# Query columns in another order, three stacking DMAs for twelve, one DMA for the maxima, one K copy for both passes

### What does this kernel compute?

```python
xn = layernorm(x)
q = rope((xn @ Wq + bq).reshape(B, T, 16, 16).transpose(0, 2, 1, 3))
k = rope(xn @ Wk + bk)                     # one head for all queries
v = xn @ Wv + bv
att = softmax(where(causal, einsum('bhqd,bkd->bhqk', q, k) / 4, -inf))
x = x + einsum('bhqk,bkd->bhqd', att, v).transpose(0, 2, 1, 3).reshape(B, T, C) @ Wo + bo
xn = layernorm(x)
scores = xn @ Wr + br                      # the top 2 of 8 experts
w = softmax(where(top2, scores, -inf))
x = x + sum_e w[e] * (gelu(xn @ W1[e] + b1[e]) @ W2[e] + b2[e])
```

### What does the change do?

The columns of Wq and bq are put in another order on the chip, so that the partitions of one query tile are (row of a pair, pair) and not (pair, row of a pair). A whole tile's part then goes to Q by one DMA. The rope table gets a second layout for the queries, and the shuffle a second pattern. The maxima are split in an order in which one DMA places them. The KS copies go: the scores matmul takes the first 96 partitions of Q and K.

```diff
-    rope = np.zeros((P, 2, T), np.float32)
+    rope = np.zeros((P, 2, 2, T), np.float32)
...
-                    load(wq[:, :, :], Wq.rearrange("(k p) n -> p k n", p=P))
+                    load(qrot[:, 0, :].rearrange("p (k n) -> p k n", k=KD), Wq.rearrange("(k p) n -> p k n", p=P))
...
-                for g in range(4):
-                    pair = 4 * t + g
-                    for part, src in ((0, qhi), (1, qhi), (2, qlo)):
-                        sp.dma_start(QQ[par][32 * part:32 * part + 32, pair, :].bitcast(F32),
-                                     src[32 * g:32 * g + 32, t, :].bitcast(F32)).then_inc(
-                                           stack_in[pair // 2], 16)
+                for part, src in ((0, qhi), (1, qhi), (2, qlo)):
+                    sp.dma_start(QQ[par][32 * part:32 * part + 32, 4 * t:4 * t + 4, :].bitcast(F32),
+                                 src[:, t, :].bitcast(F32)).then_inc(stack_in[t], 16)
...
-                for part in range(2):
-                    for one in range(2):
-                        at = H * part + one
-                        sp.dma_start(QQ[par][96 + 2 * part + one:97 + 2 * part + one, :, :].bitcast(F32),
-                                     mT[at:at + H - 1:2, :].bitcast(F32)).then_inc(m_in, 16)
+                sp.dma_start(QQ[par][96:100, :, :].bitcast(F32), mT[:, :].bitcast(F32)).then_inc(m_in, 16)
...
-                dve.stream_shuffle(qrot[:, t, :], qraw[:, t, :], ROT).then_inc(shuffled, 1)
+                dve.stream_shuffle(qrot[:, t, :], qraw[:, t, :], ROT[t // 2]).then_inc(shuffled, 1)
...
-                for one in range(2):
-                    dve.tensor_scalar(KS[one][:, :], khl[:, :].bitcast(F32), cst[:, C_SA + one:C_SA + one + 1], None,
-                                      ALU.mult).then_inc(ks_s, 1)
...
+                most = nmax[:, :, :].rearrange("p q (a o) -> p q o a", o=2)
+                hi = nsplit[:, :, 0:H].rearrange("p q (o a) -> p q o a", o=2)
...
+                dve.tensor_copy(brow[E * KF:E * KF + KD, :].rearrange("a (r g) -> a r g", g=4),
+                                qrot[E * KF:E * KF + KD, 1, 0:P].rearrange("a (g r) -> a r g", g=4)).then_inc(prep, 1)
...
+                for k in range(KD):
+                    dve.tensor_copy(wq[:, k, :].rearrange("p (t r g) -> p t r g", t=2, g=4),
+                                    qrot[:, 0, D * k:D * k + D].rearrange("p (t g r) -> p t r g", t=2, g=4))\
+                       .then_inc(prep, 1)
...
                 if n == 0:
-                    pe.wait_ge(ks_s, 2 * b + 2)
-                if n % QUARTER_BANKS == 0:
-                    pe.wait_ge(stack_in[n // QUARTER_BANKS], 16 * 6 * b + 16 * 6)
+                    pe.wait_ge(split_s, 3 * b + 2)
+                if n % (2 * QUARTER_BANKS) == 0:
+                    pe.wait_ge(stack_in[n // (2 * QUARTER_BANKS)], 16 * 3 * b + 16 * 3)
...
-                    pe.matmul(S[n % 3][:, w * i:w * i + w], QQ[par][:, h // 2, P * qt:P * qt + P],
-                              KS[h % 2][:, 0:w], start=True, stop=True)
+                    pe.matmul(S[n % 3][:, w * i:w * i + w], QQ[par][0:96, h // 2, P * qt:P * qt + P],
+                              KK[par][h % 2][0:96, 0:w], start=True, stop=True)
```

More of the change, by code:

```diff
@@ L62 @@
 POOL_PART = 1280
-PREP = 15
+PREP = 18
 ROUTE = 32
@@ L105, in constants, with rotation @@
     cos, sin = np.cos(freqs).astype(np.float32).T, np.sin(freqs).astype(np.float32).T
-    rope = np.zeros((P, 2, T), np.float32)
+    rope = np.zeros((P, 2, 2, T), np.float32)
     for r in range(P):
[L108 to L113, removed]
+        for kind, d in enumerate(((r // 4) % HD, r % HD)):
+            if d < half:
+                rope[r, kind, 0] = cos[d]
+                rope[r, kind, 1] = -sin[d] if d < half // 2 else sin[d]
+            else:
+                rope[r, kind, 0] = 1
     return c, b, rope
-def rotation():
+def rotation(kind):
+    if kind == 0:
+        return [(i + 16) % 32 for i in range(32)]
     q = HD // 4
@@ L174, in layer @@
         KK = [[sb(f"K{p}{s}", [P, T], F32R) for s in range(2)] for p in range(2)]
-        KS = [sb(f"KS{s}", [P, T], F32R) for s in range(2)]
-        ropes = sb("ropes", [P, 2, T])
+        ropes = sb("ropes", [P, 2, 2, T])
         wq = sb("wq", [P, KD, D])
@@ L271, in layer @@
         klo_s = sem("klo_s")
-        ks_s = sem("ks_s")
         ka_s = sem("ka_s")
@@ L275, in layer @@
         split_s = sem("split_s")
-        stack_in = [sem(f"stack_in{u}") for u in range(4)]
+        stack_in = [sem(f"stack_in{t}") for t in range(2)]
         s_full = sem("s_full")
@@ L410, in _ @@
                     load(brow[0:E * KF, :], b1.rearrange("e (k p) -> (e k) p", p=P))
-                    load(brow[E * KF:E * KF + KD, :], bq.rearrange("(k p) -> k p", p=P))
+                    load(qrot[E * KF:E * KF + KD, 1, 0:P], bq.rearrange("(k p) -> k p", p=P))
                     for at, n, bias in ((0, 6, bk), (6 * HD, 2, bv)):
@@ L414, in _ @@
                              bias.partition_broadcast(n).unsqueeze(0))
-                    load(ropes[:, :, :], rope)
+                    load(ropes[:, :, :, :], rope)
                     load(wo[:, :, :], Wo.rearrange("(k p) n -> p k n", p=P))
@@ L661, in evac_mT @@
                 if not (isinstance(b, int) and b == 0):
-                    act.wait_ge(m_in, 64 * b)
+                    act.wait_ge(m_in, 16 * b)
                 act.activation(mT[:, :], M[0][0:2 * H, :], ACT.Copy).then_inc(mt_sb, 1)
@@ L778, in sin_one @@
                 kept, rot = qraw[0:rows, t, :], qrot[0:rows, t, :]
-                dve.tensor_tensor(kept, kept, ropes[0:rows, 0, :], ALU.mult).then_inc(cos_mul, 1)
-                dve.tensor_tensor(rot, rot, ropes[0:rows, 1, :], ALU.mult).then_inc(sin_mul, 1)
+                dve.tensor_tensor(kept, kept, ropes[0:rows, t // 2, 0, :], ALU.mult).then_inc(cos_mul, 1)
+                dve.tensor_tensor(rot, rot, ropes[0:rows, t // 2, 1, :], ALU.mult).then_inc(sin_mul, 1)
             def add_one(b, i, t, rows):
@@ L811, in split_q @@
                 if not (isinstance(b, int) and b == 0):
-                    for u in (2 * t, 2 * t + 1):
-                        dve.wait_ge(stack_in[u], 16 * 6 * b)
+                    dve.wait_ge(stack_in[t], 16 * 3 * b)
                 dve.tensor_copy(qhi[:, t, :], qraw[:, t, :]).then_inc(hi_s, 1)
@@ L848, in split_maxima @@
                     dve.wait_ge(mt_full, b)
-                dve.tensor_copy(nsplit[:, :, 0:H], nmax[:, :, :]).then_inc(nsplit_s, 1)
+                most = nmax[:, :, :].rearrange("p q (a o) -> p q o a", o=2)
+                hi = nsplit[:, :, 0:H].rearrange("p q (o a) -> p q o a", o=2)
+                lo = nsplit[:, :, H:2 * H].rearrange("p q (o a) -> p q o a", o=2)
+                dve.tensor_copy(hi, most).then_inc(nsplit_s, 1)
                 dve.wait_ge(nsplit_s, 2 * b + 1)
-                dve.tensor_tensor(nsplit[:, :, H:2 * H], nmax[:, :, :], nsplit[:, :, 0:H].bitcast(F32),
-                                  ALU.subtract).then_inc(nsplit_s, 1)
+                dve.tensor_tensor(lo, most, hi.bitcast(F32), ALU.subtract).then_inc(nsplit_s, 1)
             def normalise(b, i):
@@ L1070, in last @@
                 route_places(b)
-            ROT = rotation()
+            ROT = [rotation(0), rotation(1)]
             steps(dve, prologue, step, last)
@@ L1386, in prologue @@
                 pe.wait_ge(q_zero, 2)
+                pe.wait_ge(prep, 9)
                 pe.transpose(M[0][:, 0:NBIAS], brow[:, :], ident[0:NBIAS, 0:NBIAS]).then_inc(bias_row, 1)
@@ L1402, in step @@
                     project(s + 1, 1)
-                pe.wait_ge(m_in, 64 * s + 64)
+                pe.wait_ge(m_in, 16 * s + 16)
                 def before(i):
```

### What did one profiled run look like?

One profiled execution on the slowest core, in us unless ns is written; L12 is line 12 of the kernel. 1 busy time (PEld: TensorE's weight loads), 2 busy tenths in 40 slices (PEclk: granted clock), 3 DMA queues, 4 the chain that ended last, 5 costly groups with the idle time before them and its releaser, 6 DMA issues.

```text
span 1199.6 us, 24365 instructions
## 1 busy us (share of the span) xinstructions
PE 1033.9 (86%) x6849; PEld 801.3 (67%) x6903; DVE 770.4 (64%) x1688; ACT 497.9 (42%) x955; POOL 368.7 (31%) x381
## 2 busy tenths in 40 slices
PE   3779899797898979989883299999999999999996
PEld 1546565564655646566543189898989898898995
DVE  5966766776767777787325275757575757556553
ACT  1034444344343444434450055454445444544542
POOL 3000102103012040210222544545454545454542
PEclk9779999998999999989896599999999999999998
DMA  7241020210202112020001232333232323322211
GB/s 232 53 136 25 22 71 3 53 36 16 77 4 53 36 24 69 4 62 28 21 19 35 86 98 42 73 68 102 39 102 39 101 37 72 74 35 33 42 31 15
DMA packets 51415, 65.02 MB, mean 54 GB/s; under 512 B 10592, under 2 KB 40098, under 8 KB 51092
## 3 DMA queue, kind: packets, MB, share of 16 engines
q1 hardware_dynamic: 35364, 46.30, 12.8%
q0 software_dynamic: 15984, 17.86, 9.2%
HBM read 33.91 MB, written 18.02 MB: 43 GB/s over the span
## 4 chain that ended last, share of the span: by engine, by line
PE 63%; DVE 17%; issue 8%; DMA 4%; ACT 4%; SPq 2%; DVEq 1%; POOL 1%; ACTq 0%; POOLq 0%
PE S L1488 13%; PE PV L1510 7%; PE S L1510 7%; PE S L1289 6%; PE PV L1340 6%; PE T L1306 5%; PE T L1229 4%; DVE nmax L842 3%; PE T L1319 3%; PE M L1229 3%; PE M L1364 2%; PE M L1260 2%; PE S L1291 2%; DMA out<-yrow,slot_now 2%; PE M L1372 1%
## 5 line engine op out<-in xcount | busy, mean ns | idle before, releaser
L632 ACT ACTIVATE prob<-T 128x512 f32<-128x512 f32 x320 | 189.1, 598 | 262.0 <-PE T L1306 260.2
L842 DVE TENSOR_REDUCE nmax<-S 128x1 f32<-128x384 f32 (+3 forms) x352 | 208.7, 635 | 72.1 <-PE S L1291 70.9
L1488 PE MATMUL S<-W,xgT 128*128 x852 | 217.5, 404 | 9.5 <-DVE xgT L1165 8.5
L1289 PE MATMUL S<-KS,Q 128*128 128x384 f32 (+3 forms) x512 | 165.9, 387 | 38.5 <-DMA Q<-qlo 18.7
L1306 PE MATMUL T<-Q,K 128*128 128x384 f32 (+3 forms) x512 | 188.0, 437 | 10.1 <-DMA Q<-mT 10.1
L725 ACT ACTIVATE hTs<-hT 128x512 fp32r<-128x512 f32 x142 | 88.7, 624 | 251.4 <-DVE hT L1193 251.4
L1488 PEld LDWEIGHTS S<-W,xgT 128*128 128x128 f32 x852 | 156.9, 190 | 44.7 <-issue 13.7
L574 POOL DMA_INDIRECT out<-yrow,slot_now x71 | 114.8, 1617 | 168.7 <-DVE yrow L1182 158.1
L1193 DVE TENSOR_TENSOR hT<-T,biasT 128x512 f32<-128x512 f32 x142 | 91.3, 684 | 115.8 <-PE T L1229 115.8
L492 POOL TENSOR_TENSOR rstd<-veps,minus_half 128x4 f32<-128x4 f32 x16 | 16.4, 1027 | 422.6 <-DVE veps L757 422.6
L1289 PEld LDWEIGHTS S<-KS,Q 128*128 128x128 f32 x512 | 105.4, 209 | 49.5 <-issue 27.1
(11 more groups left out here) (156 smaller groups left out, 1380.1 us busy)
## 6 DMA issues: line engine op xcount, KB each, us to landing
raw<-in_L_ffn_W SPq DMA_DIRECT2D x16, 1024.0 KB, 4.9
Q<-qhi SPq DMA_DIRECT2D x128, 64.0 KB, 2.0
xres<-in_L_attn_x SPq DMA_DIRECT2D x8, 512.0 KB, 4.6
Q<-qlo SPq DMA_DIRECT2D x64, 64.0 KB, 2.0
out<-xres SPq DMA_DIRECT2D x8, 512.0 KB, 2.9
xn_rows<-xh SPq DMA_DIRECT2D x8, 512.0 KB, 2.9
xg<-xn_rows,tok_now POOLq DMA_INDIRECT x71
out<-yrow,slot_now POOLq DMA_INDIRECT x71
```

What stands on the lines that cost most here:

```text
L632: act.activation(prob[:, k, :], TT[k % 2][:, :], ACT.Exp).then_inc(exps, 1)
L842: dve.tensor_reduce(nmax[:, qt, h:h + nh], S[n % 3][:, 0:nh * w].rearrange("p (h w) -> p h w", h=nh), AX.X, ALU.max, negate=True).then_inc ...
L1289: pe.matmul(S[n % 3][:, w * i:w * i + w], QQ[par][:, h // 2, P * qt:P * qt + P], KS[h % 2][:, 0:w], start=True, stop=True)
L1488: last = pe.matmul(S[c][:, :], xgT[par][rows][:, P * k:P * k + P], Wf[:, bass.ds(2 * WE * half + WE * part + F * k + 512 * c, 512)], start ...
```

### How long did it take before?

| what | before |
|---|---|
| time, median of 3 runs | 1200.98 us (1200.61 to 1201.01) |
| the profiled execution | 1201.34 us, span 1199.6 us |
| TensorE busy | 1033.9 us (86%) |
| VectorE busy | 770.4 us (64%) |
| ScalarE busy | 497.9 us (42%) |
| granted TensorE clock, mean | 0.951 of full speed |
| Q<-qhi, 128 DMAs of 64 KB | 2.0 us from issue to landing |
| xn_rows<-xh, 8 DMAs of 512 KB | 2.9 us from issue to landing |
| DMA rate in the first of 40 slices (30 us) | 232 GB/s |

### What happened to the run time?

Run time went up by 2.6%.

| | before | after |
|---|---|---|
| time, median | 1200.99 us (1200.61 to 1203.63) | 1232.36 us (1230.66 to 1233.33) |
| ratio to before | 1 | 1.0255 (1.0235 to 1.0274) |
| the profiled execution | 1201.34 us, span 1199.6 us | 1231.63 us, span 1229.8 us |
| TensorE busy | 1033.9 us | 1049.2 us |
| VectorE busy | 770.4 us | 768.1 us |

The kernel got 2.55% slower, some 31 us. The first view of the changed kernel is TensorE's waits from 60 to 640 us (total us, times, longest us), beside the earlier trace rows.

What follows compares the result with a forecast made beforehand. It took TensorE as nearly always busy in the attention half, stopping mostly at step heads. Savings of 8 + 3 + 3 - 3 + 3 = 14 us, of which 11 were taken, gave 1190 us, range 1183 to 1198.

Steps and rivals of the forecast that it cites:

- the gain of 2 us in each of four steps: Head of the four attention steps that waited for the stack: fewer, larger stacking DMAs save about 2 us each, 8 in all.
- A term that the prediction put at nothing: Scores matmul in the attention: the forecast sum has no term for taking 96 partitions.
- The VectorE copies: Other three attention steps: without the two KS copies, 0.88 us a batch, 0.9 us saved each, about 3 in all.
- What the prologue was to give back: Prologue, before the first step: its own KS copies and maxima issues left out give back about 3 us.
- The setup: Before the attention: rope table larger by 0.52 MB, 2.3 us, and new Wq and bq copies, 0.8 us; counted as 3 lost.
- The maxima's DMA: Step heads: four issues of 2.70 us become one of about 0.65; 3 us counted, 2 of them in the last step.
- The way to the other side: Step heads: stack waits turn wholly into waits for VectorE's chain, setup's 3 us stay, 1204 us; slower given 0.07.

### Why was the prediction wrong?

It forecast 1190 us and a chance of 0.07 for slower; the changed kernel took 1232.36 us, 2.55% more than before.

- **Main cause: the first score bank waits for a whole query tile.** The step that failed is the gain of 2 us in each of four steps, 8 in all, from stacking the queries with fewer DMAs. Before, the first score bank needed six DMAs of 64 KB, which carry two pairs of heads; after, it needs three of 256 KB, which carry all four. The prediction counted issues (three of 0.6 us instead of six) and sized a landing of 256 KB at 2.4 to 2.9 us, by a 512 KB store to DRAM that took 2.9. This term was wrong even in its sign: the landing took 5.1 to 6.9 us, so the first bank started 8.3 us after the first issue and not 5.3 as before in the prologue (the heads and scores of the first batch, ahead of the first step), and 8.4 against 6.5 in the second step. In place of 8 us gained in the steps, the seven steps lost 22.2 us. The whole tile came no later than before (in the prologue 8.3 us after the first issue, against an estimated 9.0: the twelfth issue 7.0 us after the first, and 2.0 of landing); what came later was the half that the first bank needs. With two pairs to a DMA and a wait for those alone, the columns ordered to suit and all else of the change kept, the bank started 5.0 us after the first issue, the seven steps took 507.1 us as before (529.4 in the changed kernel), and the ratio fell from 1.0255 to 1.0023: 2.3%, some 28 of the 31 us.

- **What the lateness cost in the steps.** Of the 22.2 us 13.6 were more idle time, which fits TensorE's waits ahead of the first score banks (33.2 us from 60 to 640 us instead of 18.1), and 8.6 the same matmuls taking longer, with the granted clock at 0.93 instead of 0.96 on average. That the idling lowered the clock is not shown for these 8.6 us. In the second step the clock was 0.61 over the 4 us in which the scores began, but before it was 0.68 at the same place; and with the stack alone put back to pairs of heads (1208.55 us) the matmuls of the steps also took 7.5 us more than before, at 0.94, with no more idle time.

- **A term that the prediction put at nothing: the scores matmul on 96 partitions.** It took K and Q without the maxima's rows as the same matmul with fewer VectorE copies. In every kernel run here with 96 partitions the clock stayed at 1.2 GHz through the prologue's scores, with TensorE busy 4.00 of 4.00 us from 50 to 54 us, and from the first of the 44 score banks to the maxima's DMA it took 35.7 to 36.3 us. In every one with 128 partitions, 32 of them zeros, the clock rose to 2.4 GHz between 46 and 50 us of the execution, and the same stretch took 28.9 to 30.4 us. The Trainium skill, page "TensorE: Matmul & The Clock Gate", Part 1, says that the gated state is the default and that sustained activity of the engine releases it; these traces agree for 128 partitions and differ for 96, where in the changed kernel an engine that shows as busy 4.00 of every 4.00 us from 46 to 74 us was not released. Putting the 128 partitions back in the changed kernel gave 1224.71 us, 0.7% less.

- **The VectorE copies.** Leaving them out was to give 0.9 us in each of three steps. Taking out the copies alone left the kernel before at a ratio of 1.0023: 0.6 us gained over the seven steps, about 6 us lost in the prologue to the clock.

- **What the prologue was to give back.** The copies and the three maxima issues left out were to give 3 us there. With and without the copies in the kernel before, the first score bank came 5.3 us after the first stacking issue; the first softmax matmul came 7.2 us behind the maxima's issue instead of 7.7. So 0.5 us of the 3 show.

- **The setup was sized about right.** Forecast 3.1 us for a rope table twice as large and the new copies; the first stacking issue came 2.8 us later (34.62 against 31.79), and 1.2 to 2.2 us later in the four other kernels with this setup.

- **The maxima's DMA was right in kind.** One issue of 0.70 us took the place of four in 2.71, and TensorE's wait for it fell from 10.1 to 3.4 us. In the last step, where 2 us were forecast, TensorE waited 3.4 us for the maxima instead of 4.8, a gain of 1.4. The stretch behind the last maxima shortened by 3.1 us, but it shortened by 2.4 too where only the copies were taken out and the maxima's DMAs stayed, so the rest isn't shown to be theirs. Over the same steps TensorE's waits for VectorE's normalised rows rose from 10.2 to 14.2 us, so most of the gain seems to have gone there; that is read from the two sums alone. With both causes undone, the maxima's gain and the longer setup together left the kernel at 0.9985 of before.

The way to the other side that it named, stack waits turning into VectorE waits at 1204 us, was not the one that came: the stack wait itself grew.

### What carries over to other kernels?

Merging DMAs saves issue time, but what waits for the first piece then waits for all of it: size the merge by the first consumer, as the kernel with two pairs to a DMA did (half the DMAs, first bank 5.0 us after the first issue instead of 5.3). Take the landing of a merged DMA from one of the same kind and shape, not from a transfer between other memories. And a matmul on fewer partitions isn't the same matmul: look at the granted clock where TensorE starts cold, before calling it free.

### What was not expected of the hardware?

- **Landing by size.** SBUF to SBUF into 32 partitions, with others of their kind in flight, 64 KB landed in 2.0 us, 128 KB in 3.3 to 3.6, 256 KB in 5.1 to 6.9. While the large ones ran, the 16 DMA engines were busy 0.73 of the time at 116 GB/s (34.6 to 42.9 us). The Trainium skill, page "DMA: Bandwidth & Descriptors", section "Rules for kernel authors", advises to coalesce many small transfers into one large one; here twelve DMAs merged into three cost the time, and merged into six they did not. The same page of the Trainium skill, section "Anatomy of one DMA", has a fit, made on another path of descriptors, that would give an estimate of 2.6 us for 256 KB; the measurement decides. Whether the 32 partitions of the destination, the 128 of the source or the three in flight at once set that rate was not tried and stays open.
- **The clock and the partitions.** In the prologue, 44 score banks with TensorE busy nearly throughout ran at 1.2 GHz from first to last on 96 partitions, in four kernels, and in three kernels on 128 partitions the clock rose to 2.4 GHz. No run had another number of partitions, and why 96 do not raise the clock stays open. In the steps, where the scores alternate with softmax matmuls on 128 partitions, no loss by the 96 shows: 507.1 us stacked by two pairs and 506.6 with only the copies out, against 507.2 before, and with whole tiles 529.4 on 96 against 528.5 on 128. The 514.5 us of the kernel that stacks by pairs has no comparison on 128.
